# Three pieces of the downward matmuls move in front of the turning of the maxima's rows

**Profile.** One profiled execution on the slowest core, in us unless ns is written; L12 is line 12 of the kernel. 1 busy time (PEld: TensorE's weight loads), 2 busy tenths in 40 slices (PEclk: granted clock), 3 DMA queues, 4 the chain that ended last, 5 costly groups with the idle time before them and its releaser, 6 DMA issues.

```text
span 556.7 us, 8574 instructions
## 1 busy us (share of the span) xinstructions
PE 498.2 (89%) x3361; PEld 370.0 (66%) x3369; DVE 361.9 (65%) x875; ACT 245.9 (44%) x382; POOL 80.4 (14%) x106
## 2 busy tenths in 40 slices
PE   7986898999989979999899879999899799989883
PEld 4773325889764457879764458879744588889673
DVE  5388846648965577668755677588846658424555
ACT  4573485441037756630048647520068448310343
POOL 7063132000002230000003120000023020000010
PEclk9997999999999999999999999999999899999998
DMA  4630001600000014010000023000000000000000
GB/s 115 228 85 1 2 2 27 134 1 2 1 4 1 1 36 108 0 39 1 3 1 1 0 66 78 1 20 2 5 0 1 1 2 0 1 20 2 0 1 19
DMA packets 13248, 14.11 MB, mean 25 GB/s; under 512 B 2465, under 2 KB 12136, under 8 KB 12992
## 3 DMA queue, kind: packets, MB, share of 16 engines
q1 hardware_dynamic: 12664, 10.68, 7.8%
q0 software_dynamic: 544, 2.88, 1.4%
HBM read 10.84 MB, written 2.52 MB: 24 GB/s over the span
## 4 chain that ended last, share of the span: by engine, by line
PE 67%; DVE 18%; issue 6%; ACT 6%; POOL 3%; POOLq 0%; DVEq 0%; ACTq 0%
PE ps L1073 13%; DVE negmax L1380 7%; PE ps L863 7%; PE ps L865 7%; PE ps L864 7%; PE ps L1007 6%; PE ps L981 5%; PE ps L909 4%; ACT hidT L669 3%; PE ps L1157 2%; PE ps L905 2%; PE ps L1131 2%; PE ps L892 2%; POOL ln_s L564 2%; PE ps L1090 1%
## 5 line engine op out<-in xcount | busy, mean ns | idle before, releaser
L1380 DVE TENSOR_REDUCE negmax<-ps 128x2 f32<-128x768 f32 (+3 forms) x88 | 97.6, 1125 | 21.7 <-PE ps L909 20.0
L669 ACT ACTIVATE hidT<-ps 128x1024 f32<-128x1024 f32 x80 | 78.9, 1030 | 57.8 <-PE ps L981 57.6
L1073 PE MATMUL ps<-down,hidT 128*128 128x128 f32 x768 | 99.0, 279 | 1.6 <-DVE hidT L1488 1.6
L1073 PEld LDWEIGHTS ps<-down,hidT 128*128 128x128 f32 x768 | 95.5, 194 | 3.2 <-DVE hidT L1488 2.0
L1488 DVE TENSOR_TENSOR hidT<-silu,ps 128x512 f32<-128x512 f32 x88 | 59.4, 684 | 43.2 <-PE ps L865 30.5
L564 POOL TENSOR_TENSOR ln_s<-ln_s,power 128x1 f32<-128x1 f32 (+2 forms) x36 | 26.8, 745 | 394.3 <-DVE ln_s L1327 316.9
L700 ACT ACTIVATE silu<-ps 128x512 f32<-128x512 f32 x88 | 52.1, 597 | 48.3 <-PE ps L865 48.1
L863 PE MATMUL ps<-x_hi,up_hi 128*128 128x512 f32 x176 | 70.5, 400 | 0.0
L865 PE MATMUL ps<-x_hi,up_lo 128*128 128x512 f32 x176 | 68.8, 391 | 0.0
L864 PE MATMUL ps<-x_lo,up_hi 128*128 128x512 f32 x176 | 68.6, 390 | 0.0
L909 PE MATMUL ps<-kstack,qstack 96*128 96x128 bf16 (+3 forms) x256 | 57.3, 304 | 4.0 <-DVE hidT L1488 2.6
(11 more groups left out here) (202 smaller groups left out, 737.3 us busy)
## 6 DMA issues: line engine op xcount, KB each, us to landing
qstack<-q_scr SPq DMA_DIRECT2D x9, 384.0 KB
hidT<-in_L_ffn_w POOLq DMA_DIRECT2D x2, 1408.0 KB, 11.0
down<-in_L_ffn_w SPq DMA_DIRECT2D x4, 320.0 KB, 3.7
q_scr<-qparts SPq DMA_DIRECT2D x9, 128.0 KB
xin<-in_L_attn_x SPq DMA_DIRECT2D x4, 256.0 KB, 4.5
out<-y SPq DMA_DIRECT2D x4, 256.0 KB, 2.3
kstack<-k_scr SPq DMA_DIRECT2D x27, 32.0 KB
f<-in_L_ffn_W SPq DMA_DIRECT2D x2, 256.0 KB, 8.5
```

Of the source, the lines that this page charges most:

```text
L669: sc.activation(probs[:, slot(n), :].rearrange("p (a n) -> p a n", a=2), ps[:, pair:pair + 2, :], ACT.Exp, scale=SCALE0).then_inc(act_exp, 1)
L1073: last = mm(ps[:, DOWN_BANKS[t], cols(e)], hidT[:, EXPERT_TILES[e][j], cols(t)], down[:, e * (FULL + 1) + j, :], start=(e == 0 and j == 0) ...
L1380: ve.tensor_reduce(negmax[:, qt, h0:h0 + 2 * hn].rearrange("p (a h) -> p a h", a=2), ps[:, pair:pair + 2, 0:hn * n].rearrange("p a (h n) - ...
```

**Timings so far.**

- median of 3 runs: 556.46 us (556.39 to 557.5)
- the profiled execution: 558.43 us, its span 556.7 us
- TensorE busy (matmuls): 498.2 us, 89%
- VectorE busy: 361.9 us, 65%
- ScalarE busy: 245.9 us, 44%
- chain that ended last: TensorE 67%, VectorE 18%, issue 6%, ScalarE 6%
- largest lines of that chain: L1073 (downward matmuls) 13%, L1380 (maxima) 7%
- granted TensorE clock, 275.00 to 284.70 us: 0.82
- granted TensorE clock, 154.30 to 162.30 us and 397.40 to 405.40 us: 1.00

**Reference program.**

```python
x = _layernorm(x + _L0_attn_ref(x, ...))   # causal, softmax over q.k / sqrt(8)
x = _layernorm(x + _L0_ffn_ref(x, ...))
x = _layernorm(x + _L1_attn_ref(x, ...))
x = _layernorm(x + _L1_ffn_ref(x, ...))

def _L0_ffn_ref(x, gate_w, w1, w2, w3):
    ...
    h = silu(einsum('td,edh->teh', xf, w1)) * einsum('td,edh->teh', xf, w3)
    y = einsum('teh,ehd->ted', h, w2)       # the downward matmuls
    out = einsum('te,ted->td', cw, y)       # cw: weights of the top 2 experts
```

**Modification.** The pieces 21, 22 and 23 are issued between the last group of scores and the turning, instead of just behind the turning. Piece 23 is the last of token tile 2 and carries that tile's signal to VectorE. Eight pieces, all of tile 3, stay behind the turning. Nothing else is touched; the functions called are those shown above.

```diff
-DOWN_EARLY = 21
+DOWN_EARLY, DOWN_LATE = 21, 24
...
                         scores_for_max(b, j)
                         if j < DOWN_EARLY:
                             experts_down(prev, j)
-                    transpose_max(b)
                     for n in range(DOWN_EARLY, DOWN_PIECES):
+                        if n == DOWN_LATE:
+                            transpose_max(b)
                         experts_down(prev, n)
```

**Predicted.** Bound by the chain maxima, parts, turning, eleven pieces, exact unit; three elements at 2.08 us give 6.2 us, up to 6.5 us with element 2's whole wait: 556.5 - 6.3 = 550.2 us, range 548.8 to 552.2 us.

**Outcome.** The edit saved 1.6% of the run time.

The changed kernel takes 548.21 us (median of 4 runs, 547.0 to 549.63); the kernel before, timed beside it, 556.98 us (556.39 to 558.46, 4 runs). The ratio is 0.9836, 95% interval 0.9809 to 0.9862, so it is 8.8 us faster. The profiled executions differ by more than the medians, 11.4 us of span: that of the changed kernel (547.0 us) was the fastest of its four, that of the kernel before (558.43 us) one of the slower.

What follows compares the result with a forecast made beforehand.

Steps and rivals of the forecast that it cites:

- The turning doesn't come later: TensorE's wait before the turning: three moved pieces take 2.08 us, just less than the 2.29 us wait.
- The copy of the turned rows stays hidden: Behind the turning, element 3: last copy lands at 401.9 us, pieces end at about 403.3 us, 1.4 us to spare.
- The shift is passed on: After the exact units: order on all engines unchanged, VectorE's mixing gets tiles sooner, so each 2.08 us shift carries through.
- The clock: TensorE: one low stretch costs 1.6 us; four more from denser work would give 556.6 us; slower overall 0.02.

Runs made afterwards that it cites:

- second comparison: The changed kernel, with no further edit, timed again beside the kernel before: 547.26 us beside 558.32 us, ratio 0.9826.
- the last pair: Kernel before with three downward pieces left out, wait kept: 548.25 us; the same with seven idle matmuls in the wait: 546.95 us.

**Why the kernel gained more than predicted.**

The prediction forecast 550.2 us, 6.3 us less than the 556.46 us of before; measured were 8.8 us less (548.21 beside 556.98 us, ratio 0.9836, 0.9809 to 0.9862), and 547.26 beside 558.32 us (ratio 0.9826, 0.9793 to 0.9858) in a second comparison.

**The main cause is the one forecast: three pieces of the downward matmuls now run in a wait of TensorE, and the stretch between the turning and the exact units is shorter by them.** The wait for the parts of the maxima fell from 2.3 to 0.3 us in each of batch elements 1 to 3. In elements 1 and 3 the pieces behind the turning went from 7.63 to 5.62 us, and the first exact unit came 2.01 us sooner after the turning. Three times that is 6.0 us, where the prediction had 6.2 us. The second cause is the clock of TensorE: without the wait it was not seen to fall behind the turning, which is worth some 2.4 us more by an estimate from three such falls in two traces, and of this the prediction's sum held 0.2 us at most.

**The turning doesn't come later: right.** Three pieces took 2.17 us, less than the 2.29 us wait.

**The copy of the turned rows stays hidden: right.** In element 3 its last part was issued at 391.2 us and landed 2.2 us later, at 393.4 us; the first exact unit's load stood at 394.8 us, right behind the last piece.

**The shift is passed on: right.** VectorE, ScalarE and GpSimd got their work sooner and gave none of it back: from the first exact unit of one element to the turning of the next the two traces run in step to 0.2 us, and the profiled pair ends 11.4 us apart.

**The clock: wrong, and this is the step that failed.** The eleven pieces took 9.26 us in element 2 of the profiled execution and 7.63 us in the others. The prediction saw that, counted at most the 2.3 us wait for this element, and named the clock only as a danger: denser work might bring more low stretches. The opposite happened. The low stretch stood just behind the wait, and it went with the wait: the pieces behind the turning took 5.62 us in element 2 as well, so this element gained 3.64 us, of which 1.6 us are the clock.

Four observations carry this, beyond the first pair:

- With seven idle matmuls put in the wait and no piece moved, the kernel took 555.67 us beside 558.32 us (ratio 0.9958, 0.9936 to 0.998, which is 1.1 to 3.6 us). It had more to do, the same order, and was faster; behind its three turnings the granted clock was 1.00.
- The kernel before, profiled a second time, had two stretches at the lower level, behind the turnings of elements 2 and 3; in element 3 the eleven pieces took 9.26 us again, at a granted clock of 0.82.
- With one piece moved instead of three, 1.6 us of the wait were left, and one low stretch was there: the ten pieces behind the turning of element 3 took 8.59 us.
- With three pieces left out of the downward matmuls ahead of the turning and nothing in the wait, so that the stretch behind the turning was as short as in the changed kernel but the wait stayed 2.3 us, a low stretch was there (eight pieces in 6.77 us); with that wait filled by idle matmuls as well, none was (5.62 us).

In all, four traces with a wait of 1.6 us or more had five such stretches behind twelve turnings, each trace at least one, and four traces with 0.4 us or less had none behind twelve. The two traces of the kernel before hold three, 1.5 for each execution, at 1.6 us each: 2.4 us, about what the filled wait alone gained (2.3 us by its ratio). The changed kernel isn't at the lower level for less time in all: between 20 us and the last 4 us the first traces of both kernels show 17.0 us of it, but in the changed kernel none of that lies behind a turning. The times of the last pair, 548.25 and 546.95 us, differ in the same direction, but their intervals overlap, so it is the traces and the filled wait that show the effect, not that pair of times. The Trainium skill, page "TensorE: Matmul & The Clock Gate", section "A second HAM failure mode: psum-queue depth-cycling", describes TensorE idling often for short times between groups of matmuls and its clock going back and forth between its levels for it. The traces here show the like with one wait in each element: of nine waits of 2.3 us four were followed by a low stretch, at 1.4 to 1.6 us each.

**What stays open.** 6.0 us by the shorter stretches and 2.4 us of clock behind the turnings make 8.4 us, near the measured 8.8 us; the second comparison gave 9.7 us by its ratio, and the first profiled pair of executions differs by 11.4 us. In that pair the largest further part lies at the start: the first turning came at 151.39 instead of 154.32 us, through code that is the same, where 60 idle matmuls took 219 instead of 314 ns by their medians. The kernel before also ran them at 219 ns when profiled again, but then had three low stretches of 3.4 us ahead of its first turning, where the changed kernel had one of 6.8 us, and reached it at 153.38 us only; the changed kernel, profiled again, at 151.21 us. Whether two early starts of the changed kernel are chance or come with it, no run here tells. The same surplus stands between two kernels without a fall behind a turning: the changed one (547.26 us) took 8.4 us less than the one with idle matmuls in the wait and nothing moved (555.67 us), where the shorter stretches give 6.0 us; in their traces the missing 2.4 us lie ahead of the first turning (151.21 and 153.58 us). The fastest executions of the kernel before, with a span of 551.6 us, must have been early too: with 8.0 us from each turning to the exact units, 112.7 us from there to the next turning and 150.2 us behind the last, as in its traces, their first turning is estimated at 152 us.

With a third of the move, one piece, the kernel gained 4.6 us (ratio 0.9917, 0.9889 to 0.9946) where its shorter stretches give 2.0 us; with the low stretches behind its turnings fallen from 1.5 to one, that makes 2.8 us, and the near end of the interval is 3.0 us. That surplus isn't accounted for. Single executions of the kernel before ranged from 553.37 to 559.21 us, and one took 561.79 us, so a part of such differences is which executions a comparison holds.

**What to carry to other kernels.**

Work that nobody waits for belongs in a wait of the engine that sets the time, ahead of the instruction that ends the wait, as long as what is left behind it still covers the transfer started there: here 5.6 us of pieces over a copy that landed 4.4 us after the turning began. When costing such a move, look also at the clock just behind the wait in several elements: a group of like instructions that takes 9.26 us once and 7.63 us otherwise shows what the idle time costs beyond its own length. A few idle matmuls in the wait are a cheap way to find out how much of a gain is the clock's (here 0.4%).

**What the runs showed of the hardware.**

- A wait of 1.6 to 2.3 us of TensorE between busy stretches was followed by a fall to the lower level in five of twelve cases, each time starting between 0.5 us ahead of the turning and 1.5 us behind its start, and costing 1.4 to 1.6 us; waits of 0.3 to 0.4 us in the same place were followed by none in twelve. This is also what the Trainium skill, page "TensorE: Matmul & The Clock Gate", section "What's actually happening", lets one expect, where the clock is set by how busy TensorE has been of late.
- A low stretch can cost far less than the 1.6 us behind a turning. The changed kernel had one from 198.2 us on, for 3.4 us, and lost 0.16 us by it (113.07 instead of 112.91 us from the first exact unit of element 1 to the next turning): the wait of TensorE for VectorE behind it (line 1139), 1.4 us long before, is gone from the list of waits of this element.
- The granted clock of the records reads 1.00 over the start in both first traces, while the same idle matmuls took 314 ns in one and 219 ns in the other. Over the start the durations of like instructions are the better witness of the clock.
